# Attention probabilities weighed for two slots at a time, expert tiles split over two slots, small projections moved to even slots

## The chip, the cores and the metric

The kernel runs on one core of one Trainium2 chip. The metric is device time in microseconds (us). The engines: PE multiplies matrices, DVE reduces and combines, ACT applies functions, POOL does elementwise work and indirect DMAs, SP issues most DMAs. Each has its own in-order queue; they meet at semaphores.

## The reference

One transformer block on x of shape 8 x 512 x 128: layer norm, then differential attention (8 heads, two softmax maps each, of which the second is subtracted) and a mixture of experts (one shared expert and the best two of eight), both added to x.

```python
xn = layernorm(x)
# attention: qs, ks: b, s, 8 heads, 2 maps, 8;  vs: b, s, 8 heads, 16
scores = einsum('bqhif,bkhif->ibhqk', qs, ks) * 8 ** -0.5
atts = softmax(scores);  att = atts[0] - diff_weight * atts[1]
o = einsum('bhqk,bkhe->bqhe', att, vs)
attn = ((rmsnorm(o) * norm_w) @ Wo.T + bo) * (1 - diff_weight)
# experts, width 256
gates = sigmoid(xn @ Wg);  w = top-2 gates, divided by their sum
shared = silu(xn @ Ws1) * (xn @ Ws3) @ Ws2
routed = sum over the two experts e of w_e * (silu(xn @ We1) * (xn @ We3)) @ We2
out = x + attn + (shared + routed) / 3
```

## The kernel before

All engines run one loop over slots, from -11 to 133. Slots 0 to 127 are the attention: each batch has 16 slots (s = slot % 16; four groups of four head maps, four tiles of 128 keys), and a slot has four steps k = 0 to 3. In a step PE makes one score tile for the exp (`score_exp`, transposed scores, into bank ST) and one for the row maximum of the slot 11 further on (`score_max`, into bank S); the two use different halves of the array's rows. DVE reduces the second (`row_max`), ACT takes the exp of the first (`exp_tile`, into `probs`, a ring of NP = 8 tiles, two slots). The row maxima are turned (`max_parts` on DVE, `do_mT` on PE, `copy_m` on ACT) and laid by four DMAs (`lay_m` on SP) into rows of `qop` that `score_exp` multiplies in; it waits for them at s = 0 and s = 8.

At k = 1 PE weighs the slot before (`weigh`: eight matmuls, four tiles of probabilities times v, in four column groups, accumulated in bank O over four slots). Behind it stands `other(slot)`: by s, transposes of the result (`do_oT`), of the normalised rows (`do_nT`), of the maxima (`do_mT`), the output projection (`do_proj`), and the projections of later batches (`do_q`, `do_k`, `do_v`), all into bank F[2]. The engines that empty it do so at k = 1 (ACT) or k = 2 (DVE: `residue_q`, `residue_k`, `add_proj`).

Expert work is cut in 55 tiles of 256 tokens: 16 of the shared expert (tokens in place) and 39 routed ones, whose rows POOL scatters into DRAM by expert (`scatter`, 64 indirect DMAs), SP loads (`load_tile`, three slots ahead), PE transposes (`do_xsT`, at k = 1 of the tile's slot) and ACT copies (`copy_xsT`). `up(j, 0)` and `up(j, 1)`, four matmuls each as the trace counts them, make the two halves of the hidden layer in F[0] and F[1] at k = 3 of the tile's slot. In the next slot ACT takes tanh, DVE forms `gate_u` at k = 0 and `gate_hid` at k = 1, each behind that step's row maximum, and at k = 3 PE runs `down`, into F[2]. `TILE_AT` says in which slot each tile stands: the shared ones in slots 10, 12, ... 40, the routed ones from 43 to 114, about every 1.87 slots. Routing (`route`) runs on DVE and POOL in slots 10 to 18. `claim` makes PE wait until the last user of an F bank is done. Slots 119 and on load the experts' results and combine them.

The order of PE's work in a slot, where it stands in the code:

## Time and profile before

| | us |
|---|---|
| median of 3 runs | 683.49 (681.16 to 685.84) |
| the profiled execution | 682.44 |
| its span, first to last instruction | 680.5 |
| mean granted clock of PE | 0.948 |
| PE busy | 625.5 |
| DVE busy | 479.4 |
| ACT busy | 401.4 |
| POOL busy | 243.7 |

The profile is of one execution. Busy times are of the engine's instructions; a matmul's end is modelled, so PE's blocks are best measured from the start of one to the start of the next. In the rows below, L992 is `score_max`, L1011 `score_exp`, L1025 `weigh`, L1043 `do_xsT`, L1059 `up`, L1071 `down`, L750 `row_max`, L772 `gate_u`, L781 `gate_hid`, L805 `squares`, L818 `add_proj`, L255 `lay_m`, L410 `scatter`.

### The profile page before, as it was taken

To read this page: it belongs to the slowest core of one execution; us is meant where nothing else is said; L and a number is where in the kernel's file an instruction comes from. 1 tells how busy PE (TensorE), PEld (TensorE's weight loads), DVE (VectorE), ACT (ScalarE), POOL (GpSimd) and SP (SyncE) were. 2 spreads that over 40 slices of the span, in tenths; PEclk is the share of its full clock that TensorE was granted. 3 is DMA by queue.
4 is the path that set the end of the run, shared out by engine and by line. 5 is a ranking of instruction groups with operands and counts; after the bars stand their busy time and mean duration, and the time that the engine had idled before them with its cause. 6 is when DMAs were issued, how large, how long until landed. Compare 5 with 4: busy or idle time off the path is not lost.

```text
span 680.5 us, 11161 instructions
## 1 busy us (share of the span) xinstructions
PE 625.5 (92%) x3570; PEld 329.9 (48%) x3570; DVE 479.4 (70%) x1025; ACT 401.4 (59%) x782; POOL 243.7 (36%) x328
## 2 busy tenths in 40 slices
PE   6798989999999999999999989999999989999894
PEld 5344444555455545555455445555545445555332
DVE  6897566788777876677666676667676766677274
ACT  3005564565656656666666566666666656666772
POOL 7304450257667850233133321333233223323211
PEclk9657798999999999999999899999999999999997
DMA  4619149021313123152423314243242422210292
GB/s 116 189 55 165 16 101 151 3 67 44 102 40 111 48 77 113 41 171 71 115 86 105 107 45 133 82 117 104 68 121 75 138 75 72 85 50 13 69 254 63
DMA packets 54754, 62.26 MB, mean 91 GB/s; under 512 B 7048, under 2 KB 38792, under 8 KB 54696
## 3 DMA queue, kind: packets, MB, share of 16 engines
q1 hardware_dynamic: 49832, 51.68, 28.7%
q0 software_dynamic: 4544, 9.35, 4.3%
q10 hardware_dynamic: 320, 0.52, 0.3%
q8 instruction: 29, 0.48, 0.3%
q14 instruction: 29, 0.24, 0.1%
HBM read 27.50 MB, written 16.59 MB: 65 GB/s over the span
## 4 chain that ended last, share of the span: by engine, by line
PE 70%; DVE 16%; issue 7%; ACT 3%; DMA 1%; POOL 1%; SPq 1%; DVEq 0%; ACTq 0%
PE F L1059 16%; PE O L1025 15%; PE ST L1011 13%; PE F L1071 9%; DVE rowmax L750 6%; PE S L992 6%; DVE hid L781 4%; DVE ub L772 3%; PE F L931 2%; PE F L979 1%; PE F L963 1%; PE F L922 1%; PE F L1043 1%; PE ST L992 1%; PE F L926 1%
## 5 line engine op out<-in xcount | busy, mean ns | idle before, releaser
L750 DVE TENSOR_REDUCE rowmax<-S 128x1 f32<-128x512 f32 x490 | 323.8, 683 | 164.2 <-PE S L992 163.5
L586 ACT ACTIVATE probs<-ST 128x512 f32<-128x512 f32 x490 | 265.8, 595 | 82.3 <-PE ST L1011 78.7
L992 PE MATMUL S<-kop,qop 62*128 62x512 f32 x490 | 198.1, 477 | 7.7 <-DMA kop<-kparts 3.0
L1011 PE MATMUL ST<-qop,kop 64*128 64x512 f32 x490 | 182.5, 451 | 8.5 <-ACT probs L586 5.5
L1025 PE MATMUL O<-probs,vop 128*32 128x512 f32 x1024 | 151.5, 625 | 0.1
L421 POOL DMA_INDIRECT yt<-ysb,xst x78 | 76.6, 982 | 123.4 <-DMA yt<-ysb,xst 109.6
L1011 PEld LDWEIGHTS ST<-qop,kop 64*128 64x128 f32 x490 | 74.3, 188 | 79.7 <-issue 37.6
L992 PEld LDWEIGHTS S<-kop,qop 62*128 62x128 f32 x490 | 81.2, 192 | 26.1 <-DVE rowmax L750 21.5
L380 POOL TENSOR_SCALAR o_inv<-o_inv,ndw 128x8 f32<-128x8 f32 x32 | 10.2, 319 | 202.1 <-DVE o_inv L796 201.9
L1059 PE MATMUL F<-xsT,wrt_all 128*128 128x256 f32 x312 | 76.6, 389 | 2.2 <-ACT xsT L567 1.3
L410 POOL DMA_INDIRECT xs<-xn,slot_i x64 | 62.2, 971 | 25.4 <-DVE rowmax L750 16.4
L1059 PEld LDWEIGHTS F<-xsT,wrt_all 128*128 128x128 f32 x312 | 56.2, 190 | 21.4 <-ACT xsT L567 15.5
L1071 PE MATMUL F<-wrt_all,hid 128*128 128x128 f32 x312 | 44.4, 285 | 12.7 <-DVE hid L781 5.8
L1071 PEld LDWEIGHTS F<-wrt_all,hid 128*128 128x128 f32 x312 | 37.8, 191 | 25.6 <-ACT o_all L554 6.3
L1025 PEld LDWEIGHTS O<-probs,vop 128*32 128x32 f32 x1024 | 23.0, 109 | 50.8 <-issue 39.4
L573 ACT ACTIVATE tb<-F 128x512 f32<-128x512 f32 x55 | 32.8, 597 | 15.3 <-PE F L1059 14.9
L781 DVE TENSOR_TENSOR hid<-F,ub 128x512 f32<-128x512 f32 x55 | 37.5, 682 | 0.0
L772 DVE SCALAR_TENSOR_TENSOR ub<-tb,F 128x512 f32<-128x512 f32 x55 | 37.3, 678 | 0.0
L579 ACT ACTIVATE ysb<-F 128x256 f32<-128x256 f32 x39 | 15.0, 384 | 31.2 <-PE F L1071 31.2
L1059 PE MATMUL F<-xT,wsh 128*128 128x256 f32 x128 | 31.9, 392 | 0.0
L554 ACT ACTIVATE o_all<-F 128x272 f32<-128x272 f32 x32 | 12.7, 398 | 27.3 <-PE F L963 27.3
L963 PEld LDWEIGHTS F<-ident,oT 128*128 128x128 f32 x128 | 13.7, 143 | 28.5 <-issue 27.6
(141 smaller groups left out, 563.6 us busy)
## 6 DMA issues: line engine op xcount, KB each, us to landing
wrt_all<-in_wexp SPq DMA_DIRECT2D x39, 384.0 KB, 3.1
qop<-qparts SPq DMA_DIRECT2D x64, 128.0 KB
kop<-kparts SPq DMA_DIRECT2D x60, 128.0 KB
xs<-xst SPq DMA_DIRECT2D x13, 387.0 KB, 9.6
xst<-xs SPq DMA_DIRECT2D x39, 129.0 KB, 2.9
base<-in_x SPq DMA_DIRECT2D x8, 256.0 KB, 3.7
xn<-yt SPq DMA_DIRECT2D x8, 256.0 KB, 5.0
out_x<-base SPq DMA_DIRECT2D x8, 256.0 KB, 2.8
```

The lines of the kernel that those rows point to most:

```text
L410: G.indirect_dma_start(xs[:, :], bass.IndirectOffsetOnAxis(ap=slot_i[:, k, i:i + 1], axis=0), xn[:, i, :], None).then_inc(s_sc, 16)
L421: G.indirect_dma_start(yt[:, :], bass.IndirectOffsetOnAxis(ap=xst[r % NX][:, i, D:W].bitcast(i32), axis=0), ysb[r % 2][:, i, :], None).the ...
L573: A(tb[j % 2][:, :, :].rearrange("p c t -> p (c t)"), F[0][:, :], ACT.Tanh, scale=0.5).then_inc(s_th, 1)
L586: A(probs[:, n % NP, :], st_bank(n)[:, :], ACT.Exp, scale=SCALE).then_inc(s_p, 1)
L750: V.reduce_max(rowmax[hf][:, 1 - k % 2, q // 2 % HC, (2 * q + k // 2) % QT:(2 * q + k // 2) % QT + 1], s_bank(n)[:, :], AX).then_inc(s_mx, 1)
L772: V.scalar_tensor_tensor(out=ub[j % 2][:, :, :].rearrange("p c t -> p (c t)"), in0=tb[j % 2][:, :, :].rearrange("p c t -> p (c t)"), scala ...
L781: V.tensor_tensor(hid[j % 2][:, :, :].rearrange("p c t -> p (c t)"), F[1][:, :], ub[j % 2][:, :, :].rearrange("p c t -> p (c t)"), ALU.mul ...
L992: mm(s_bank(n)[:, :], qop[b % 2][at:at + TERMS, c, t * P:(t + 1) * P], kop[b % 2][at:at + TERMS, c, :], start=True, stop=True, tile_positi ...
L1011: mm(st_bank(n)[:, :], kop[b % 2][at:at + BAND, c, t * P:(t + 1) * P], qop[b % 2][at:at + BAND, c, :], start=True, stop=True, tile_positio ...
L1025: last = mm(O[VW * j:VW * (j + 1), :], vop[b % 2][:, t, (4 * g + j) // MAPS, :], probs[:, n % NP, :], start=(t == 0), stop=(t == QT - 1), ...
L1059: last = mm(bank[:, c * TOK:(c + 1) * TOK], weights(j)[:, at:at + P], tokens(j), start=True, stop=True)
L1071: last = mm(bank[:, i * P:(i + 1) * P], hid[j % 2][:, c, i * P:(i + 1) * P], weights(j)[:, 2 * FF + c * P:2 * FF + (c + 1) * P], start=(c ...
```

## The change

- `weigh` runs at even slots only, for the two slots before; `probs` holds 12 tiles (three slots), and `exp_tile` waits for the weighing of slot - 3.
- Every tile stands at an even slot: routed ones at 38, 40, ... 114, shared ones at 10, ... 36 and at 116 and 118. `up(j, 0)` stays at k = 3 of the tile's slot, `up(j, 1)` comes at k = 1 of the next.
- `other` and the ACT copies behind it, and the layer norm's transposes and gate matmuls, are at k = 3 of even slots (`rest`), behind `up(j, 0)`, and at k = 1 of odd ones, behind `up(j, 1)`. q, k and v move from s = 7, 8, 10 to s = 8, 10, 12; `residue_q`, `residue_k` and `add_proj` to k = 3; `lay_half` of the first half from s = 9 to s = 11.
- `do_xsT` and `copy_xsT` come in the slot before the tile's, at k = 3, ahead of `down` of the tile before.
- tanh, `gate_u` and `gate_hid` work in place in `hid`; `tb` and `ub` go.
- POOL scatters four row sets in a slot instead of three.

```diff
     LN_EPS, RMS_EPS = 1e-5, 2.0 ** -23
-    VW, NP = 32, 8
+    VW, NP = 32, 12
     TOK = 256
...
     RT_TILES = BATCH * SEQ * TOPK // TOK + E - 1
...
     LEAD = 11
-    SH_AT = [10 + 2 * i for i in range(SH_TILES)]
-    RT_AT = [43 + 71 * r // (RT_TILES - 1) for r in range(RT_TILES)]
-    TILE_AT = SH_AT + RT_AT
+    RT_AT = [38 + 2 * r for r in range(RT_TILES)]
+    SH_AT = [at for at in range(10, SLOTS, 2) if at not in RT_AT][:SH_TILES]
+    TILE_AT = sorted(SH_AT + RT_AT)
     LOAD_Y0 = RT_AT[-1] + 5
...
     LN_AT = [None, None, 0, 1, 3, 4, 6, 7]
...
     def routed(j):
-        return j - SH_TILES if j is not None and j >= SH_TILES else None
+        return RT_AT.index(TILE_AT[j]) if j is not None and TILE_AT[j] in RT_AT else None
     def shared(j):
-        return j if j is not None and j < SH_TILES else None
+        return SH_AT.index(TILE_AT[j]) if j is not None and TILE_AT[j] in SH_AT else None
+
+    def tile_of(r):
+        return TILE_AT.index(RT_AT[r])
+
+    def rest(slot):
+        return 3 if slot >= 0 and slot % 2 == 0 else 1
...
         return LN_AT.index(slot) if slot in LN_AT else None
...
         xsT = [sb(f"xsT{i}", [P, TOK]) for i in range(2)]
-        tb = [sb(f"tb{i}", [P, FC, TOK]) for i in range(2)]
-        ub = [sb(f"ub{i}", [P, FC, TOK]) for i in range(2)]
         hid = [sb(f"hid{i}", [P, FC, TOK]) for i in range(2)]
...
                 if r >= NW:
-                    sp.wait_ge(s_y, SH_TILES + r - NW + 1)
+                    sp.wait_ge(s_y, tile_of(r - NW) + 1)
                 sp.dma_start(wrt[r % NW][:, :], wexp[bass.ds(e, 1), :, :].rearrange("e p f -> (e p) f")).then_inc(s_wl[r % NW], 16)
...
                     sp.wait_ge(s_sc, 16 * TOPK * NT)
...
                     lay_half(b + 1, 1)
-                if s == 9 and 1 <= b + 2 < BATCH:
+                if s == 11 and 1 <= b + 2 < BATCH:
                     if b >= 0:
...
                     lay_half(b + 2, 0)
...
                 if slot >= SCAT0:
-                    for i in range(3):
+                    for i in range(4):
                         if scat < TOPK * NT:
...
                             scatter(scat)
...
                 if r >= 2:
-                    act.wait_ge(s_h3, SH_TILES + r - 1)
+                    act.wait_ge(s_h3, tile_of(r - 2) + 1)
                 A(xsT[r % 2][:, :], F[0][:, 0:TOK], ACT.Copy).then_inc(s_xtc, 1)
...
                 if j >= 2:
-                    act.wait_ge(s_u, j - 1)
-                A(tb[j % 2][:, :, :].rearrange("p c t -> p (c t)"), F[0][:, :], ACT.Tanh, scale=0.5).then_inc(s_th, 1)
+                    act.wait_ge(s_y, j - 1)
+                A(hid[j % 2][:, :, :].rearrange("p c t -> p (c t)"), F[0][:, :], ACT.Tanh, scale=0.5).then_inc(s_th, 1)
             def copy_y(r):
-                act.wait_ge(s_y, SH_TILES + r + 1)
+                act.wait_ge(s_y, tile_of(r) + 1)
                 if r >= 2:
...
                 A(ysb[r % 2][:, :, :].rearrange("p s d -> p (s d)"), F[2][:, 0:TOK], ACT.Copy).then_inc(s_yc, 1)
...
                 if n >= NP:
-                    act.wait_ge(s_av, slot - 1)
+                    act.wait_ge(s_av, slot - 2)
                 A(probs[:, n % NP, :], st_bank(n)[:, :], ACT.Exp, scale=SCALE).then_inc(s_p, 1)
...
             def gate_exp(b0, b1, bank):
...
                         exp_tile(slot, k)
-                    if k == 1:
+                    if k == rest(slot):
                         if s % 4 == 0 and slot >= 4 and slot <= SLOTS:
...
                         if s == 1 and b >= 1:
...
                             copy_m(2 * (b + 1))
-                        if s == 7 and 1 <= b + 2 < BATCH:
-                            copy_q(b + 2)
-                        if s == 8 and 1 <= b + 2 < BATCH:
-                            copy_k(b + 2)
-                        if s == 10 and 0 <= b + 1 < BATCH:
-                            copy_v(b + 1)
                         x = norm_at(slot - 2)
...
                             copy_xT(x)
-                        r = routed(tile_at(slot))
+                        if s == 8 and 1 <= b + 2 < BATCH:
+                            copy_q(b + 2)
+                        if s == 10 and 1 <= b + 2 < BATCH:
+                            copy_k(b + 2)
+                        if s == 12 and 0 <= b + 1 < BATCH:
+                            copy_v(b + 1)
+                    if k == 1 and slot == PREFIX_AT:
+                        copy_prefix()
+                    if k == 3:
+                        r = routed(tile_at(slot + 1))
                         if r is not None:
                             copy_xsT(r)
-                        if slot == PREFIX_AT:
-                            copy_prefix()
...
         def _(dve):
...
                 dve.wait_ge(s_th, j + 1)
-                if j >= 2:
-                    dve.wait_ge(s_hid, j - 1)
-                V.scalar_tensor_tensor(out=ub[j % 2][:, :, :].rearrange("p c t -> p (c t)"),
-                                       in0=tb[j % 2][:, :, :].rearrange("p c t -> p (c t)"), scalar=1.0, in1=F[0][:, :],
+                V.scalar_tensor_tensor(out=hid[j % 2][:, :, :].rearrange("p c t -> p (c t)"),
+                                       in0=hid[j % 2][:, :, :].rearrange("p c t -> p (c t)"), scalar=1.0, in1=F[0][:, :],
                                        op0=ALU.add, op1=ALU.mult).then_inc(s_u, 1)
...
                 dve.wait_ge(s_h3, j + 1)
-                if j >= 2:
-                    dve.wait_ge(s_y, j - 1)
                 V.tensor_tensor(hid[j % 2][:, :, :].rearrange("p c t -> p (c t)"), F[1][:, :],
-                                ub[j % 2][:, :, :].rearrange("p c t -> p (c t)"), ALU.mult).then_inc(s_hid, 1)
+                                hid[j % 2][:, :, :].rearrange("p c t -> p (c t)"), ALU.mult).then_inc(s_hid, 1)
...
                 dve.wait_ge(s_y, j + 1)
...
                             inverse(b, (s - 5) // 4)
-                        if s == 7 and 1 <= b + 2 < BATCH:
+                    if k == 3:
+                        if s == 8 and 1 <= b + 2 < BATCH:
                             residue_q(b + 2)
-                        if s == 8 and 1 <= b + 2 < BATCH:
+                        if s == 10 and 1 <= b + 2 < BATCH:
                             residue_k(b + 2)
...
                             add_proj(b - 1, b == BATCH)
-                    if k == 3:
                         if slot in COMBINE_AT:
...
                     do_mT(2 * (b + 1))
-                if s == 7 and 1 <= b + 2 < BATCH:
+                if s == 8 and 1 <= b + 2 < BATCH:
                     do_q(b + 2)
-                if s == 8 and 1 <= b + 2 < BATCH:
+                if s == 10 and 1 <= b + 2 < BATCH:
                     do_k(b + 2)
-                if s == 10 and 0 <= b + 1 < BATCH:
+                if s == 12 and 0 <= b + 1 < BATCH:
                     do_v(b + 1)
...
             pe.wait_ge(s_idb, 2)
...
                     if k == 1:
-                        if 1 <= slot <= SLOTS:
+                        if 2 <= slot <= SLOTS and slot % 2 == 0:
+                            weigh(slot - 2)
                             weigh(slot - 1)
-                        other(slot)
+                        if slot == PREFIX_AT:
+                            do_prefix()
+                    j = tile_at(slot)
+                    if j is not None and k == 3:
+                        up(j, 0)
+                    j = tile_at(slot - 1)
+                    if j is not None and k == 1:
+                        up(j, 1)
+                    if k == rest(slot):
                         x = norm_at(slot - 2)
...
                             do_xT(x)
-                        if slot == PREFIX_AT:
-                            do_prefix()
-                        r = routed(tile_at(slot))
+                        other(slot)
+                    if k == 3:
+                        r = routed(tile_at(slot + 1))
                         if r is not None:
                             do_xsT(r)
-                    if k == 3:
                         j = tile_at(slot - 1)
...
                             down(j)
-                        j = tile_at(slot)
-                        if j is not None:
-                            up(j, 0)
-                            up(j, 1)
...
 def kernel(**inputs):
```

## Rows read from the trace of the kernel before

**Rows 1.** The page: busy time, share of the span, instructions; one group's row.

```profile
PE 625.5 (92%) x3570; PEld 329.9 (48%) x3570; DVE 479.4 (70%) x1025; ACT 401.4 (59%) x782; POOL 243.7 (36%) x328
...
L410 POOL DMA_INDIRECT xs<-xn,slot_i x64 | 62.2, 971 | 25.4 <-DVE rowmax L750 16.4
```

**Rows 2.** The page: the chain that ended last, by engine.

```profile
PE 70%; DVE 16%; issue 7%; ACT 3%; DMA 1%; POOL 1%; SPq 1%; DVEq 0%; ACTq 0%
```

**Rows 3.** Busy time by stretch: length, each engine's busy us (instructions), clock, DMA.

```profile
52.80:106.70 53.90, 48.72 (x240) 24.64 (x240) 34.53 (x105) 29.41 (x59) 25.50 (x39) 0.80 0.56 106
106.70:139.40 32.70, 30.67 (x166) 16.41 (x166) 26.73 (x59) 17.75 (x33) 6.42 (x11) 0.95 0.45 55
139.40:242.30 102.90, 99.23 (x597) 53.89 (x596) 82.26 (x173) 63.34 (x118) 70.95 (x87) 1.00 0.22 69
187.70:215.10 27.40, 26.48 (x161) 14.27 (x160) 20.50 (x38) 16.65 (x31) 19.59 (x25) 1.00 0.15 48
242.30:629.20 386.90, 367.08 (x2209) 197.53 (x2208) 268.45 (x513) 251.34 (x496) 111.67 (x146) 1.00 0.30 90
300.34:309.55 9.21, 9.19 (x55) 4.76 (x54) 7.61 (x20) 6.20 (x12) 4.78 (x6) 1.00 0.24 72
453.10:462.07 8.97, 8.72 (x55) 4.68 (x54) 6.26 (x11) 6.48 (x13) 1.27 (x2) 1.00 0.67 198
```

**Rows 4.** Timeline, PE: start us, us, engine line op count [idle before, releaser]; slots 80, 81, 57.

```profile
453.10 0.50 PE L1011 MATMUL ST<-qop,kop 64*128 64x512 f32 x1
...
453.77 0.16 PEld L1025 LDWEIGHTS O<-probs,vop 128*32 128x32 f32 x8 [0.37 <-issue]
...
453.77 1.07 PE L1025 MATMUL O<-probs,vop 128*32 128x512 f32 x8
454.77 0.44 PE L1043 MATMUL F<-ident,xst 128*128 128x128 f32 x2
...
455.92 1.97 PE L1059 MATMUL F<-xsT,wrt_all 128*128 128x256 f32 x8
457.82 0.49 PE L1011 MATMUL ST<-qop,kop 64*128 64x512 f32 x1
...
461.01 1.13 PE L1071 MATMUL F<-wrt_all,hid 128*128 128x128 f32 x8 [0.20 <-DVE hid L781]
...
339.43 1.13 PE L1071 MATMUL F<-wrt_all,hid 128*128 128x128 f32 x8
340.40 1.89 PE L1059 MATMUL F<-xsT,wrt_all 128*128 128x256 f32 x8
```

**Rows 5.** Timeline, DVE, slot 81.

```profile
458.38 0.69 DVE L750 TENSOR_REDUCE rowmax<-S 128x1 f32<-128x512 f32 x1 [1.39 <-PE S L992]
458.99 0.68 DVE L772 SCALAR_TENSOR_TENSOR ub<-tb,F 128x512 f32<-128x512 f32 x1
459.58 0.69 DVE L750 TENSOR_REDUCE rowmax<-S 128x1 f32<-128x512 f32 x1
460.19 0.68 DVE L781 TENSOR_TENSOR hid<-F,ub 128x512 f32<-128x512 f32 x1
```

**Rows 6.** Timeline, DVE, slots 50 and 52.

```profile
303.55 0.28 DVE L805 CUSTOM_DVE_ANT_0 sq<-o_n 128x128 f32<-128x128 f32 x1
...
304.96 0.68 DVE L750 TENSOR_REDUCE rowmax<-S 128x1 f32<-128x512 f32 x1
...
313.70 1.12 DVE L818 SCALAR_TENSOR_TENSOR base<-F,o_ss,base 128x128 f32<-128x128 f32 x4
```

**Rows 7.** Timeline, SP's and PE's rows about slots 120 and 8.

```profile
639.52 2.50 SPq L255 DMA_DIRECT2D qop<-mrows  x4
...
643.37 0.50 PE L1011 MATMUL ST<-qop,kop 64*128 64x512 f32 x2 [1.39 <-DMA qop<-mrows]
...
87.33 2.54 SPq L255 DMA_DIRECT2D qop<-mrows  x4
...
93.62 0.47 PE L1011 MATMUL ST<-qop,kop 64*128 64x512 f32 x1 [0.65 <-ACT probs L586]
```

## The prediction

> **What bounds the kernel now.** I read the engine shares first: PE is busy 92% of the span, DVE 70% [rows 1]. The chain that ended last is 70% PE and 16% DVE [rows 2], so PE sets the pace and DVE comes in at certain points. Then the stages [rows 3]: slots 16 to 37 take 102.9 us, slots 38 to 115 (the 39 routed tiles and two shared ones) 386.9 us, at the full clock; only the start, slots 0 to 9, has a mean clock of 0.80. Then the timeline of one pair of slots, 80 and 81, with a routed tile [rows 4], which shows PE as a string of blocks. From a block's start to the next one's: four score matmuls 0.67 (453.10 to 453.77), one slot's weighing 1.00, transposes of the tile's rows and four score matmuls 1.15, `up` 1.90 (455.92 to 457.82); in the odd slot score, weighing, oT, score, and `down` at 461.01, for which the row names hid. The pair takes 8.97 [rows 3].
>
> Why 461.01: DVE's four instructions of the odd slot go in order at a pitch of 0.60 [rows 5]: row max at 458.38 (0.56 behind the score block's start), ub, row max, hid, end 460.87, and `down` starts 0.14 later. So an odd slot cannot start `down` earlier than **3.20** behind its own start, whatever PE does in between. I use 3.20, and 0.16 from the end of a row max to the matmul that reuses its bank.
>
> **The change, part by part.**
>
> *Blocks.* `up` in two halves: a `down` that `up` follows takes 0.97 to the next block (339.43 to 340.40), against 1.06 (461.01 to the pair's end); an `up` behind `down` lasts 1.89, one behind a score block 1.97 [rows 4]. So entering a full-array block costs about 0.10 and leaving it 0.09. A half is 4 of 8 matmuls: 0.86 + 0.20 = 1.06, two halves 2.12, 0.2 more than now. Work put directly behind a half saves the crossing: proj, v, q or k add 0.86 to 0.90, a set of four transposes 0.44.
> Two weighings in one piece: the trace has none. One is eight matmuls in two passes; its block is 1.00, of which 0.09 is leaving. Bounds: 1.82 (no crossing at all) and 2.00 (nothing saved). I take 1.90: one leaving saved.
> The bigger edits of storage (tb, ub dropped, probs 12 deep, `copy_xsT` at k=3 of the slot before) cost nothing: probs[n%12] is free since the weighing of slot-3 is over, and ACT is busy under two thirds of the stage of slots 38 to 115 [rows 3]. Four scatters a slot instead of three are 4 x 0.97 = 3.9 us of POOL [rows 1] in a slot of about 4.8 and hold `unpack` up by 1.0 at most; the squares that wait for it start 3.7 into the slot. They end at slot 33, ahead of the loads for slot 38. The transposes of tile rows now stand in the odd slot, in front of `down`, in the wait for hid: hidden while that wait is there, 0.3 when it isn't.
>
> *A pair after the change.* Even slot: score 0.67 + weighings 1.90 + score 0.67 + half 1.06 = **4.30**, more if `other` has work there: 4.74 with mT, 5.16 with q or k, 5.20 with proj or v. Odd slot: score 0.67, half 1.06 (1.50 with oT or nT), score, transposes, `down`. Its second row max ends 2.45 in, so the score block ends at 2.94, transposes 0.28, `down` 0.99: **4.21**. Pair 0/1 (numbers of slots within a batch): 8.51 where it was 8.97.
> What follows for each pair of a batch, where DVE is late:
> - 2/3: four squares with their sums hold DVE 1.41 (303.55 to 304.96 [rows 6]). Only 1.06 of `up` now lies behind them, not 1.92, so the row max of k=3 ends 1.53 into the odd slot; its score block ends at 2.02 (now 1.16) and the slot takes 5.46. Pair 9.76 (now 9.21 [rows 3]).
> - 4/5: add_proj (four, pitch 0.26 [rows 6]) moves behind proj at the end of the even slot, so the odd slot's first row max starts at 1.14, hid ends 3.84. 5.20 + 4.98 = 10.18.
> - 6/7 and 14/15: 4.74 + 4.28 = 9.02; but mT is now at k=3. copy_m ends 0.70 into the odd slot and lay_m's four DMAs follow. From the first of these issues to the first score that needs them is 3.85 (639.52 to 643.37, the row names this DMA) [rows 7]. That makes 4.74 + 0.72 + 3.85 = **9.31**: 0.3 of new waiting. Behind lay_m SP has the loads of the tile three slots on: about 1.2 later and still 5 us early.
> - 8/9 and 10/11: q and k with their residues (0.68, on DVE, behind an ACT copy of 0.60) at the end of an even slot push the first row max to 1.35 and hid's end to 3.84: 5.16 + 4.99 = 10.15 each. lay_half moves to s=11 and is needed ten slots on: free (SP needs some 5 us for its eight issues, and the loads behind it have as much to spare).
> - 12/13: v and its copy delay tanh slightly: 5.20 + 4.40 = 9.60.
> Sum of a batch with routed tiles: 8.51+9.76+10.18+9.31+10.15+10.15+9.60+9.31 = **76.97**. With shared tiles (no transposes, `down` 1.06) the same way: **77.1**.
>
> *Stages, against [rows 3].*
> - Slots 38 to 115: first five pairs 48.5, three batches 230.9, batch 6 without q and k 73.7, pairs 112 and 114 18.3: 371.4 against 386.9, **-15.5**. It holds 39 tiles instead of 41, which is near half of it.
> - Slots 16 to 37: 77.1 + 28.4 + about 1 for routing steps on DVE = 106.5 against 102.9, **+3.6**. Here there are no tile-row transposes to hide, and q now stood in an odd slot's wait.
> - Slots 10 to 15: 29.2 against 27.4 for the same three pairs of a later batch, and 32.7 with the first batch's extras of 5.3, which I keep: **+1.8**.
> - Slots 116 to the end: two tiles (slots 116, 118) more: 18.1 against 14.2 (629.2 to 643.4, [rows 7]), +3.9; against it, in the four pairs of slots 120 to 127, which hold only exps and weighings, a weighing no longer waits in each slot for the exp issued just ahead of it: I take 0.3 a pair, -1.2: **+2.7**.
> - Slots 0 to 9: now PE runs eight score matmuls in a row, paced by DVE (34.5 busy of 53.9), then does its other work while DVE is idle. In pairs with blocks between, they overlap: DVE's load is some 38 (40 row maxes at 0.60, six layer norms of about 2.2, a few small ones), PE's 33 at full clock, more at the low one. Against it, lay_m at slot 7 comes half a slot later. Bounds -10 and +2; I take **-4**.
> Sum: -15.5+3.6+1.8+2.7-4 = -11.4. The profiled execution is 682.4 (span 680.5 plus 1.9 around it), the median of the runs 683.5. 682.4 - 11.4 = **671**.
>
> **A rule that speaks against a term.** In the weighing block all eight weight loads stand in its first 0.16 us [rows 4]: the second pass's loads ran while the first pass's matmuls, begun at once, were streaming. The Trainium skill, page "TensorE: Matmul & The Clock Gate", Part 3 (The mechanism), says that weight loads overlap with running matmuls only when the row group differs; the weighing uses all rows. By that rule a second weighing could not preload, and a pair of weighings would be 2.00 or a little more. The row shows overlap within one weighing, not between two. The sum by the row's bound is 671, by the rule 677.
>
> **Rivals.**
> - Weighings in one piece save nothing (2.00 and a load of 0.11): 0.1 to 0.2 in each of the 53 pairs of slots 10 to 115, +5 to +11: **677**. For it: no row shows two in a row.
> - The start gains fully (-10) and the weighings take 1.82: **661**.
> - The waits swallow it: an odd slot is 4.2 with little PE work in it (3.20 + 1.0) and every 0.2 that DVE is later than I count costs 59 x 0.2 = 12: **682**, no change. For it: DVE already sets `down`. Against: hid's time is counted from a measured pitch.
> - Slower: the mask rows land late. At slot 8 the first score came 6.3 behind lay_m's first issue (87.33 to 93.62, with the fill DMAs queued behind it [rows 7]; the exp that the row names was long done). If it takes 2.45 more than 3.85 in all 13 places from slot 24 to 120: +32, **703**. It turns to over 1% slower from 1.5 us each. Against: the other place in [rows 7] has 3.85, and the fills are issued by slot 14.
>
> **How the numbers follow.** Forecast 671 (665 to 676) 0.50; weighings save nothing 0.15; full gain 0.12; no change 0.13; slower 0.10. About 1% is what a measurement of this kernel tells from no change: faster is below 676.7. That is 0.50, 0.12 and a third of the first rival: 0.67. Same: 0.23. Slower: 0.10. The range reaches from 657 (the full gain and 0.07 per pair more) to 684 (no change with its own error).
>
> **What would show it.** Two weighings 1.90; halves 1.06; even plain slots 4.3 and odd ones 4.2, with `down` 3.2 to 3.3 into the slot; slot 2 of a batch followed by an odd slot of 5.4; PE waiting on mask rows by 0.3 at s=0 and s=8; slots 38 to 115 in 371, slots 16 to 37 in 106. Wrong if even slots show waits before the second score block, or if the mask rows' wait is over 1 us.

## The result and the profile after

| | before | after |
|---|---|---|
| median of the timed runs, us | 683.49 (17 runs, 677.82 to 687.64) | 689.35 (17 runs, 683.90 to 693.60) |
| ratio to before, with 95% interval | | 1.0082 (1.0053 to 1.0111) |
| profiled execution, us | 682.44 | 692.08 |
| its span | 680.5 | 690.2 |
| mean granted clock of PE | 0.948 | 0.928 |

The changed kernel is 0.8% slower, where 671 (657 to 684) was forecast. The profiled execution (692.08) is one of the slower ones: three of the 17 took 684.0 at a mean clock of 0.937, so the stages below, which add up to 9.7 more than before, overstate the median's 5.9. Ratios compare executions in the fast state alone, each set with executions of the kernel before in the same session; this leaves out one execution of experiment 8. From the page of the changed kernel come the engines' shares (they answer to [rows 1]), the granted clock in 40 slices, the chain by engine (to [rows 2]) and the row maxes' group (busy us and mean ns of one, then the idle time before them and what ended most of it).

```profile
PE 625.9 (91%) x3570; PEld 339.5 (49%) x3570; DVE 480.2 (70%) x1025; ACT 394.0 (57%) x782; POOL 243.8 (35%) x328
...
PEclk9555899999999789999999999999999999999877
...
PE 66%; DVE 12%; DMA 5%; SPq 5%; ACT 4%; issue 4%; POOL 2%; DVEq 0%; ACTq 0%
...
L755 DVE TENSOR_REDUCE rowmax<-S 128x1 f32<-128x512 f32 x490 | 321.2, 682 | 132.8 <-PE S L993 131.3
```

The totals hardly move: PE was busy 625.5 and is busy 625.9, DVE 479.4 and 480.2. The counts of their instructions are the same (3570 and 1025), so neither has more to do. In the last row DVE stands idle for PE's scores by 131.3 in all, so DVE is not full, it is only late in places. What changed is where PE stands idle and at which clock it goes on, and the clock row points at two places: slices 14 and 15 (about 224 to 259 us), with 7 and 8, and the last three, with 8, 7 and 7. The same row of the kernel before:

```profile
PEclk9657798999999999999999899999999999999997
```

It has 9 at both places but for the last slice. The stages show them. These are the windows of the changed kernel, in the columns of [rows 3]: slots 0 to 9, 10 to 15, 16 to 37, 38 to 115, 116 to the end; then the pair 80/81, slot 35, slots 116 to 119, slots 120 to 125.

```profile
54.18:104.63 50.45, 46.66 (x231) 23.83 (x231) 34.45 (x105) 28.10 (x58) 25.49 (x39) 0.76 0.58 98
104.63:138.60 33.97, 31.52 (x167) 16.63 (x167) 27.81 (x62) 17.84 (x34) 6.41 (x11) 0.95 0.40 72
138.60:256.57 117.97, 102.12 (x598) 56.39 (x599) 82.23 (x172) 62.17 (x119) 75.42 (x92) 0.94 0.23 73
256.57:629.71 373.14, 359.65 (x2173) 200.03 (x2172) 265.00 (x507) 245.81 (x493) 107.02 (x141) 1.00 0.30 90
629.71:690.20 60.49, 44.67 (x237) 19.12 (x236) 28.88 (x99) 30.76 (x61) 9.73 (x16) 0.82 0.38 109
...
459.77:468.27 8.50, 8.50 (x54) 4.89 (x54) 6.26 (x11) 6.05 (x13) 1.64 (x3) 1.00 0.78 201
...
228.91:246.40 17.49, 6.63 (x27) 4.20 (x26) 5.73 (x16) 3.26 (x6) 8.40 (x11) 0.61 0.21 65
...
629.71:647.73 18.02, 15.96 (x102) 9.10 (x101) 7.60 (x19) 11.27 (x22) 3.97 (x6) 1.00 0.06 17
647.73:668.50 20.77, 17.28 (x80) 5.22 (x82) 9.25 (x33) 12.60 (x26) 1.76 (x3) 0.75 0.83 234
```

And the one window of the kernel before that [rows 3] lacks, its slots 120 to 125:

```profile
643.37:659.69 16.32, 16.25 (x81) 5.19 (x82) 9.30 (x33) 12.96 (x26) 1.54 (x3) 1.00 0.89 251
```

| stage | before | forecast change | measured change | miss |
|---|---|---|---|---|
| ahead of slot 0 | 52.80 | 0 | +1.4 | +1.4 |
| slots 0 to 9 | 53.90 | -4 | -3.5 | +0.5 |
| slots 10 to 15 | 32.70 | +1.8 | +1.3 | -0.5 |
| slots 16 to 37 | 102.90 | +3.6 | +15.1 | +11.5 |
| slots 38 to 115 | 386.90 | -15.5 | -13.8 | +1.7 |
| slot 116 to the end | 51.30 | +2.7 | +9.2 | +6.5 |

The misses add up to 21.1, which is what lies between the profiled execution's span (690.2) and the forecast span (671 less 1.9 around it). Two stages hold 18 of them.

**The steady part went as forecast.** The timeline of PE for the pair 80/81 of the changed kernel (start, duration, what; the score blocks merged to their first row), to be laid beside [rows 4]:

```profile
459.77 0.49 PE L1012 MATMUL ST<-qop,kop 64*128 64x512 f32 x1 [0.26 <-DMA qop<-mrows]
...
460.44 1.92 PE L1026 MATMUL O<-probs,vop 128*32 128x512 f32 x16
462.30 0.49 PE L1012 MATMUL ST<-qop,kop 64*128 64x512 f32 x1
...
462.96 1.13 PE L1060 MATMUL F<-xsT,wrt_all 128*128 128x256 f32 x4
464.02 0.49 PE L1012 MATMUL ST<-qop,kop 64*128 64x512 f32 x1
...
467.23 1.11 PE L1072 MATMUL F<-wrt_all,hid 128*128 128x128 f32 x8
468.27 0.50 PE L1012 MATMUL ST<-qop,kop 64*128 64x512 f32 x1
```

Two weighings take 460.44 to 462.30 = 1.86 (forecast 1.90), a half of `up` before a score block 462.96 to 464.02 = 1.06 (1.06), the even slot 4.25 (4.30), the odd one 4.25 (4.21), `down` starts 3.21 into the odd slot (3.20). The bracket of the first row is the mask rows' DMA, 0.26 late at s=0 (0.3). In the ten places of slots 40 to 112 this wait is 0.26 to 0.58, but for one:

```profile
611.60 0.50 PE L1012 MATMUL ST<-qop,kop 64*128 64x512 f32 x1 [1.12 <-DMA qop<-mrows]
```

**Slot 35.** Three timelines of the changed kernel around 228 to 242 us, each of one engine. POOL:

```profile
228.18 0.96 POOL L414 DMA_INDIRECT xs<-xn,slot_i  x1 [0.31 <-issue]
229.45 0.96 POOL L414 DMA_INDIRECT xs<-xn,slot_i  x1 [0.30 <-issue]
...
235.75 0.96 POOL L414 DMA_INDIRECT xs<-xn,slot_i  x1 [0.30 <-issue]
236.75 0.31 POOL L384 TENSOR_SCALAR o_inv<-o_inv,ndw 128x8 f32<-128x8 f32 x1
...
237.84 0.46 POOL L393 TENSOR_TENSOR o_n<-o_sc 128x128 f32<-128x128 f32 x1
```

DVE:

```profile
238.34 0.29 DVE L806 CUSTOM_DVE_ANT_0 sq<-o_n 128x128 f32<-128x128 f32 x1 [9.90 <-POOL o_n L393]
```

PE:

```profile
229.24 0.39 PE L1012 MATMUL ST<-qop,kop 64*128 64x512 f32 x1
240.49 0.79 PE L993 MATMUL S<-kop,qop 62*128 62x512 f32 x1 [10.86 <-DVE rowmax L755]
...
241.21 2.07 PE L1060 MATMUL F<-xT,wsh 128*128 128x256 f32 x4
```

Read from PE backwards: it waited 10.86 for a row max; the row max stood on DVE behind the squares, which had waited 9.90 for o_n; o_n is the end of `unpack` (L384, L393), due at slot 34, and POOL reached it at 236.75, straight behind the last of its scatters. The scatters start 1.27 apart (228.18, 229.45), though each is busy for 0.96. Then PE pays once more: the half of `up` lasts 2.07 where it lasts 1.13 at the full clock; the granted clock is 0.5 from 231.8 to 245.4. The slot took 17.49 with 6.63 of work on PE.

**The end.** Timeline of PE, changed kernel, slots 120 and 121:

```profile
648.16 3.61 PE L1026 MATMUL O<-probs,vop 128*32 128x512 f32 x16
...
653.95 0.63 PE L964 MATMUL F<-ident,oT 128*128 128x128 f32 x4 [1.52 <-ACT oT L551]
```

The same sixteen matmuls that took 1.92 in slot 80 take 3.61 at half the clock, and PE waits 1.52 for ACT's copy of O, which now stands at k=3, behind the exps of k=2 and k=3. Slots 120 to 125 took 20.77 at a mean clock of 0.75, before 16.32 at 1.00.

### The profile page after: what moved, and what is told of

Its sections match the earlier page's. It is cut to its first block, busy times and chain, and to the rows that moved or that the text cites. A ratio compares the mean times of both kernels' runs of the same rounds, so it can differ in the third digit from the quotient of the medians.

```text
span 690.2 us, 11104 instructions
## 1 busy us (share of the span) xinstructions
PE 625.9 (91%) x3570; PEld 339.5 (49%) x3570; DVE 480.2 (70%) x1025; ACT 394.0 (57%) x782; POOL 243.8 (35%) x328
## 4 chain that ended last, share of the span: by engine, by line
PE 66%; DVE 12%; DMA 5%; SPq 5%; ACT 4%; issue 4%; POOL 2%; DVEq 0%; ACTq 0%
PE O L1026 19%; PE ST L1012 12%; PE F L1060 10%; PE S L993 7%; PE F L1072 6%; DVE rowmax L755 5%; DMA qop<-mrows 5%; SPq L259 4%; PE F L1044 2%; POOL xs L414 1%; ACT mrows L542 1%; DVE sq L806 1%; DVE hid L775 1%; PE F L932 1%; PE F L955 1%
## 5 line engine op out<-in xcount | busy, mean ns | idle before, releaser
L755 DVE TENSOR_REDUCE rowmax<-S 128x1 f32<-128x512 f32 x490 | 321.2, 682 | 132.8 <-PE S L993 131.3
L1012 PE MATMUL ST<-qop,kop 64*128 64x512 f32 x490 | 188.3, 461 | 11.3 <-DMA qop<-mrows 9.7
L1026 PE MATMUL O<-probs,vop 128*32 128x512 f32 x1024 | 136.2, 651 | 0.0
L425 POOL DMA_INDIRECT yt<-ysb,xst x78 | 76.9, 985 | 126.7 <-DMA yt<-ysb,xst 96.9
L1060 PE MATMUL F<-xsT,wrt_all 128*128 128x256 f32 x312 | 88.2, 406 | 0.0
L384 POOL TENSOR_SCALAR o_inv<-o_inv,ndw 128x8 f32<-128x8 f32 x32 | 10.2, 319 | 213.5 <-DVE o_inv L797 213.4
L1026 PEld LDWEIGHTS O<-probs,vop 128*32 128x32 f32 x1024 | 28.5, 115 | 64.8 <-issue 48.0
L775 DVE SCALAR_TENSOR_TENSOR hid<-hid,F 128x512 f32<-128x512 f32 x55 | 37.5, 681 | 4.9 <-ACT hid L577 4.9
L782 DVE TENSOR_TENSOR hid<-F,hid 128x512 f32<-128x512 f32 x55 | 37.5, 683 | 1.2 <-PE F L1060 1.2
L1060 PE MATMUL F<-xT,wsh 128*128 128x256 f32 x128 | 37.1, 414 | 0.0
L577 ACT ACTIVATE hid<-F 128x512 f32<-128x512 f32 x55 | 32.7, 594 | 1.8 <-PE F L1060 1.8
L1060 PEld LDWEIGHTS F<-xT,wsh 128*128 128x128 f32 x128 | 22.2, 194 | 13.1 <-issue 10.8
L364 POOL TENSOR_TENSOR rstd<-ve,half 128x4 f32<-128x4 f32 x8 | 8.2, 1021 | 48.0 <-DVE ve L669 47.8
```

What stands on the lines that cost most here:

```text
L425: G.indirect_dma_start(yt[:, :], bass.IndirectOffsetOnAxis(ap=xst[r % NX][:, i, D:W].bitcast(i32), axis=0), ysb[r % 2][:, i, :], None).the ...
L577: A(hid[j % 2][:, :, :].rearrange("p c t -> p (c t)"), F[0][:, :], ACT.Tanh, scale=0.5).then_inc(s_th, 1)
L755: V.reduce_max(rowmax[hf][:, 1 - k % 2, q // 2 % HC, (2 * q + k // 2) % QT:(2 * q + k // 2) % QT + 1], s_bank(n)[:, :], AX).then_inc(s_mx, 1)
L775: V.scalar_tensor_tensor(out=hid[j % 2][:, :, :].rearrange("p c t -> p (c t)"), in0=hid[j % 2][:, :, :].rearrange("p c t -> p (c t)"), sca ...
L782: V.tensor_tensor(hid[j % 2][:, :, :].rearrange("p c t -> p (c t)"), F[1][:, :], hid[j % 2][:, :, :].rearrange("p c t -> p (c t)"), ALU.mu ...
L1012: mm(st_bank(n)[:, :], kop[b % 2][at:at + BAND, c, t * P:(t + 1) * P], qop[b % 2][at:at + BAND, c, :], start=True, stop=True, tile_positio ...
```

## The experiments

**1. The old kernel with four scatters a slot.** The theory: POOL's backlog made slot 35. The rival: it is something of the new order of slots, such as the earlier loads of the routed tiles.

```diff
                 if slot >= SCAT0:
-                    for i in range(3):
+                    for i in range(4):
```

> The kernel before with one edit: POOL issues four scatters a slot instead of three. Theory A (POOL's queue): one scatter takes 1.26 us from start to start in the changed kernel's trace (0.96 plus 0.30 to the next), so 16 slots hold 80.6 us of scatters and 6.8 us of unpacks and rms against some 77 us of slots; the unpack at slot 34 comes about 10 us late, the squares on DVE and everything behind them wait, as in the changed kernel: slot 35 about 15 us instead of 4.6, and the whole run 10 to 14 us slower than before. Theory B (the stall at slot 35 comes from the earlier loads of routed tiles, SP's wait at slot 35): routed tiles still begin at slot 43 here, so no stall and the time of the kernel before, 683.

Measured: 696.95, ratio 1.0215 (1.0160 to 1.0269). Slot 35 took 18.81. Of this kernel's timelines, PE's wait and POOL's two rows ahead of it:

```profile
241.07 0.79 PE L992 MATMUL S<-kop,qop 62*128 62x512 f32 x1 [12.64 <-DVE rowmax L750]
```

```profile
236.33 0.96 POOL L410 DMA_INDIRECT xs<-xn,slot_i  x1 [0.30 <-issue]
237.33 0.32 POOL L380 TENSOR_SCALAR o_inv<-o_inv,ndw 128x8 f32<-128x8 f32 x1
```

What follows: one figure changed in the old kernel gives the same wait (12.64 against 10.86) at the same slot, with the same work of POOL ahead of it. The cause of slot 35 is the scatter count, shown. It costs about 2% by itself, with the clock low from 230.9 to 244.6.

**2. The changed kernel with three and four scatters in turn.**

```diff
-                    for i in range(4):
+                    for i in range(3 + slot % 2):
```

> The changed kernel with seven scatters in two slots instead of eight. They then need 8.8 us of POOL and unpack 0.7 in the mean, against 9.5 to 10 us of slots. Theory A (POOL's queue): the stall in slot 35 (12.9 us with its low clock) shrinks to under 2; as the last scatter lands at about slot 37, the first routed rows may come 1 to 2 us late: the whole run 676 to 680. Theory B (the early loads make the stall): it stays, 689, since tile 38's load is issued no earlier and later work is the same.

Measured: 682.39, ratio 0.9993 (0.9963 to 1.0022), so 0.9% less than the changed kernel. The window of slot 35:

```profile
226.90:237.20 10.30, 6.50 (x26) 4.10 (x25) 5.73 (x16) 3.26 (x6) 8.52 (x11) 0.67 0.13 43
```

The slot shrinks from 17.49 to 10.30, but by the expectation under 2 of wait should have been left, and it is 4.9 more than the 5.4 of a slot without it (3.80 of idle PE, the rest work at the low clock). The time missed its 676 to 680, too. Seven scatters in two slots are 7 x 1.26 = 8.8, and with POOL's other work (about 6.5 over the sixteen slots, so 0.8 in two) they fill the 9.6 of two slots wholly, with nothing left to catch up. The direction is right, my allowance for POOL was again too small.

**3. One weighing a slot in the tail only.** The theory: pairs of weighings and the copies at k=3 let the clock fall in slots 120 to 127.

```diff
+    PAIRS = 118
     def rest(slot):
-        return 3 if slot >= 0 and slot % 2 == 0 else 1
+        return 3 if 0 <= slot <= PAIRS and slot % 2 == 0 else 1
...
-                        if 2 <= slot <= SLOTS and slot % 2 == 0:
+                        if slot > PAIRS:
+                            if slot <= SLOTS:
+                                weigh(slot - 1)
+                        elif slot >= 2 and slot % 2 == 0:
                             weigh(slot - 2)
                             weigh(slot - 1)
```

> The changed kernel, but from slot 119 on one slot is weighed at a time, at k=1 of each slot, and the copies stand at k=1 there, as before the change. Theory (tail): weighing in pairs lets PE stand idle for 2 us or more between bursts at slots 120 to 127, its granted clock falls to 0.5 there in four of the 3.4 us stretches of the trace, and a pair of weighings takes 3.5 instead of 1.9. With single weighings the clock stays full, slots 120 to 127 take 2.65 each as before, and the run is 5 to 7 us faster than the changed kernel: 683. Rival: the tail is longer because of the two shared tiles at slots 116 and 118 and of ACT's work alone: then under 2 us of gain, 688.

Measured: 687.77, ratio 1.0069 (1.0024 to 1.0113). The window of slot 116 to the end:

```profile
628.77:684.67 55.90, 44.65 (x237) 19.08 (x236) 28.96 (x99) 31.31 (x61) 9.53 (x16) 0.91 0.42 118
```

In the profiled execution the tail is 55.90 against 60.49, and slots 120 to 125 take 16.3 at the full clock, as before the change. The timed ratio moved by 0.13% only (1.0082 to 1.0069), inside both intervals, and the median is the rival's 688. The profile supports the theory (slots 120 to 125 are as short as before although two tiles stand in slots 116 and 118), the times don't confirm it: inconclusive on how often the low clock is met.

**4. The small projections at k=1 in every slot.** This undoes that part of the change alone.

```diff
     def rest(slot):
-        return 3 if slot >= 0 and slot % 2 == 0 else 1
+        return 1
```
(and the residues and add_proj on DVE from k=3 to k=2)

> The changed kernel with all small projections, transposes and copies at k=1 in even slots too (directly behind the two weighings), and residue_q, residue_k and add_proj at k=2, as they stood before. Theory (what a late piece costs in an odd slot): the mask rows come in time (pairs 6/7 and 14/15 at 9.0 instead of 9.3 to 9.6), the residues no longer delay the odd slot's row maxima (8/9 and 10/11 at 9.6 instead of 10.14), pair 12/13 0.1 longer, 4/5 as it is: 1.7 to 2.0 less for 16 slots, some 9 us after slot 36; before it POOL's backlog takes the gain away. The run at 679 to 681. Rival (position doesn't matter, the sum of PE's blocks does): the blocks behind the weighings cost 0.1 more each, so the run is 0 to 4 us slower than the changed kernel.

Measured: 686.79, ratio 1.0059 (1.0025 to 1.0093). Windows of slots 0 to 9 and 38 to 115:

```profile
54.13:115.68 61.55, 57.97 (x230) 30.89 (x230) 33.93 (x105) 29.13 (x58) 25.63 (x39) 0.61 0.55 85
...
268.41:635.79 367.38, 360.45 (x2173) 197.07 (x2173) 264.12 (x507) 246.43 (x493) 107.28 (x140) 1.00 0.31 91
```

Opposite signs: the steady part gains 5.8 (pair 14/15 takes 9.05 instead of 9.30 to 9.62, so the mask rows' wait is gone; 10/11 takes 9.64 instead of 10.14), and slots 0 to 9 lose 11.1, at a mean clock of 0.61 instead of 0.76. The loss at the start was not expected, and with it the 679 to 681 of the whole was missed. So k=3 is right for the start and wrong for the rest: the move behind `up(j, 0)` cost the steady part more than it saved in crossings (12/13 and 4/5 are 0.2 longer here).

**5. The changed kernel with POOL given time.** Routed tiles begin at slot 40 instead of 38, which gives POOL two more slots, and only four slots scatter four.

```diff
-    RT_AT = [38 + 2 * r for r in range(RT_TILES)]
+    RT_AT = [40 + 2 * r for r in range(RT_TILES)]
...
-    LOAD_Y0 = RT_AT[-1] + 5
-    COMBINE_AT = [LOAD_Y0 + 2 + b for b in range(BATCH - 1)]
+    LOAD_Y0 = RT_AT[-1] + 4
+    COMBINE_AT = [LOAD_Y0 + 1 + b for b in range(BATCH - 1)]
...
-                    for i in range(4):
+                    for i in range(4 if slot in (19, 23, 27, 31) else 3):
```

> The changed kernel with POOL's backlog taken away: three scatters a slot, four at slots 19, 23, 27 and 31 (64 by slot 37), and routed tiles at slots 40 to 116 instead of 38 to 114 (one shared tile comes back to slot 38); the loads and combines at the end stand where they stood. Theory A (the backlog of eight scatters in two slots made the stall of slot 35): slot 35 takes 5.4 like slot 51, no low clock there, and the run is 12 us faster than the changed kernel: 677. Rival: something else at slot 35 (the first routed tile's load or wait, now two slots later) stalls, at slot 37: 685 or more.

Measured: 678.00, ratio 0.9965 (0.9929 to 1.0002); the profiled execution 673.84. Windows of slots 34 and 35, and of slots 120 to 125:

```profile
224.25:233.87 9.62, 8.75 (x54) 4.65 (x53) 8.07 (x21) 5.32 (x10) 8.15 (x10) 1.00 0.13 43
...
635.69:651.50 15.81, 12.32 (x80) 4.77 (x82) 9.34 (x33) 12.59 (x26) 1.76 (x3) 1.00 0.75 212
```

The wait is gone (slot 35 takes 5.37) and by the ratios 1.2% with it, about 8 us (12.1 in slots 16 to 37 of the profiles). This is about the kernel that the prediction thought it was costing, and its median is 7 above the 671; the profiled execution is the fastest of ten. So with the backlog gone the ratio shows 0.35% less, which is not clear of no change, where 1.8% was forecast. The second row matters for the tail: pairs and copies at k=3 are still there, and the two waits of 1.52 too, yet the clock stays at 1.00 and the six slots take 15.81. So the order of work in the tail is worth -0.5 against 16.32, and the 5.0 from 15.81 to 20.77 are the clock, which doesn't fall in each execution. (The loads of the experts' results begin one slot later here; PE's order in these slots is the same.)

**6. The fifth with the projections at k=1 from slot 10 on.**

```diff
     def rest(slot):
-        return 3 if slot >= 0 and slot % 2 == 0 else 1
+        return 3 if 0 <= slot < 10 and slot % 2 == 0 else 1
```
(residues and add_proj at k=2 from slot 10)

> As the run without the backlog, and from slot 10 on the small projections and copies at k=1 of even slots too, the residues and add_proj at k=2; slots 0 to 9 keep the changed kernel's order, since with everything at k=1 they took 10 us more. Expected from the earlier run's pairs of slots (6/7 and 14/15 9.05, 8/9 9.9, 10/11 9.65): 1.3 less for 16 slots, 8 us; and in slots 120 to 127 pairs of 4.5 to 5.0 at the full clock instead of 6.1 to 7.6: 8 us. Together 677 minus 16: 661. Rival: the full clock in that run's tail was chance: then 669.

Measured: 665.54, ratio 0.9802 (0.9723 to 0.9880). That lies between the expected 661 and the rival's 669. By the ratios it takes 1.6% off the fifth, about 11 us: the gains of the fourth in the steady part and in the tail (slots 120 to 125 in 14.49 at a clock of 1.00), without its loss in slots 0 to 9.

**7. The changed kernel with `up` in one piece.** Both halves at k=3 of the even slot; a single execution.

```diff
                         up(j, 0)
-                    j = tile_at(slot - 1)
-                    if j is not None and k == 1:
                         up(j, 1)
```

> The changed kernel with the expert tile's up undivided, both halves at k=3 of the even slot (two slots still weighed in one piece). Theory (an odd slot has a floor of 4.2 us, set by DVE's row maxima and the two gates, not by PE's work in it): the even slot grows by 0.86 and the odd one stays, except in pair 2/3 where the squares are now covered: pair 0/1 9.35 instead of 8.5, some 6 us more in 16 slots, the run 35 to 40 us slower than the changed kernel: 725 to 730. Rival (PE's sum of blocks decides, one crossing less): 0.2 less in each of 55 pairs, 679.

Measured: 735.28. The window of a pair 0/1:

```profile
491.60:500.98 9.38, 9.05 (x56) 4.95 (x56) 6.27 (x11) 6.05 (x13) 1.26 (x2) 1.00 0.76 212
```

The pair takes 9.38 (5.11 + 4.27) instead of 8.50. Without the half the odd slot is no shorter than with it: 4.27 against 4.25. It has a floor that PE's work doesn't set; the timeline names DVE's row max for a wait of 0.33, 2.5 into the odd slot, and `down` starts 3.22 in, so the floor is DVE's row of four with hid at its end. The half in this odd slot is therefore free, and taking it away costs its full length in the even one. The whole is 46 slower than the changed kernel, where 35 to 40 was expected: 36.2 in slots 38 to 115, and 11.5 in slots 10 to 37, where the clock fell too (0.90 in slots 16 to 37).

**8. The changed kernel with one weighing in each slot.** The theory: the piece of two saves 0.14 but strips the odd slot of work that its floor covers, so undoing it gains wherever DVE is late.

```diff
-                        if 2 <= slot <= SLOTS and slot % 2 == 0:
-                            weigh(slot - 2)
+                        if 1 <= slot <= SLOTS:
                             weigh(slot - 1)
```

> The changed kernel with every slot weighed by itself, at k=1 of the next slot; all else as changed (halves of up, positions, scatters). Two weighings in one piece take 1.86 in the changed kernel's trace, two single ones 2.00. Theory A (PE's sum): 0.14 more in each of 59 pairs, less 5 us in the tail: 693. Theory B (the floor of the odd slot): one weighing moves into the odd slot, where PE waits for DVE anyway. Pair 0/1 then is 3.4 + 5.1 = 8.5 as now, but where DVE is late (4/5, 8/9, 10/11) or the mask rows are (6/7, 14/15) the odd slot's wait is filled: 9.4, 9.4, 9.25, 8.5, 8.5 instead of 10.2, 10.1, 10.1, 9.3 to 9.6, 9.3 to 9.6; 2/3 9.85 instead of 9.7. Some 4 less for 16 slots, 28 in all, and 5 in the tail: 657 to 665 with the stall at slot 35 still in it.

Measured: 664.07, ratio 0.9791 (0.9707 to 0.9876), by the ratios 2.9% or 20 us less than the changed kernel, and as expected. Windows of slots 38 to 115 and of slots 34 and 35:

```profile
248.53:602.15 353.62, 349.38 (x2173) 192.36 (x2172) 268.36 (x507) 242.97 (x493) 107.59 (x140) 1.00 0.31 95
...
212.26:239.14 26.88, 10.55 (x53) 5.30 (x52) 8.23 (x21) 5.32 (x10) 15.15 (x18) 0.68 0.19 61
```

Slots 38 to 115 take 19.5 less with the same 2173 matmuls; span less busy is 4.2 here and 13.5 in the changed kernel (a matmul's end is modelled, so the split of the 19.5 between idle and busy is rough). Slot 35 alone takes 23.49 here: POOL's scatters last as long as before, and the slots in which they should be done are shorter. Timeline of PE, slots 88 and 89 (s = 8, 9; starts of both slots and of the next, q and the odd slot's weighing):

```profile
476.19 0.50 PE L1012 MATMUL ST<-qop,kop 64*128 64x512 f32 x1
...
479.50 1.02 PE L923 MATMUL F<-xT,wqkvT 128*128 128x512 f32 x2
480.45 0.50 PE L1012 MATMUL ST<-qop,kop 64*128 64x512 f32 x1
...
481.12 1.06 PE L1026 MATMUL O<-probs,vop 128*32 128x512 f32 x8
...
485.55 0.50 PE L1012 MATMUL ST<-qop,kop 64*128 64x512 f32 x1
```

The odd slot takes 5.10 (480.45 to 485.55) and now holds a weighing; the even one takes 4.26 (476.19 to 480.45), where two weighings and q made it 5.16 by the forecast. The pair takes 9.36 instead of 10.13. Pairs by s, this kernel against the changed one:

| pair | 0/1 | 2/3 | 4/5 | 6/7 | 8/9 | 10/11 | 12/13 | 14/15 |
|---|---|---|---|---|---|---|---|---|
| changed | 8.50 | 9.69 | 10.18 | 9.30 to 9.60 | 10.13 | 10.14 | 9.61 | 9.30 to 9.62, once 10.18 |
| one weighing each | 8.50 | 9.83 | 9.39 | 8.64 | 9.36 | 9.28 | 9.39 | 8.64 |

Where DVE is in time (0/1) the two orders are equal: the pair of weighings saves 0.14, and the odd slot that it leaves behind holds about 0.19 of waiting for DVE. Where the odd slot is stretched by a late DVE (4/5, 8/9, 10/11) the weighing fills the stretch and the even slot is 0.85 shorter. At 6/7 and 14/15 the even slot, at whose end the maxima are turned, is shorter and the odd slot behind it longer (4.80), and PE finds the mask rows there: its timeline has no wait for them between slots 1 and 119.

**9. The fifth with one weighing in each slot.** The edits of 5 and 8 together.

> Both corrections together: each slot weighed by itself and no backlog of scatters (three a slot, four at slots 19, 23, 27, 31; routed tiles at 40 to 116). In the run with single weighings slot 35 took 23.5 us instead of the 6.4 of slot 51, since POOL's scatters last as long while the slots got shorter. If both causes are independent that wait goes: 17 less than that run, 645 to 648. Rival (POOL falls behind again, since 16 slots now are 73 us against 72 of scatters and unpacks): part of the wait stays, 650 to 655.

Measured: 650.38, ratio 0.9516 (0.9474 to 0.9558), the fastest of all: 4.8% below the kernel before. The window of slot 35:

```profile
219.01:230.11 11.10, 8.28 (x35) 4.32 (x34) 5.67 (x16) 3.26 (x6) 7.54 (x10) 0.69 0.11 36
```

The steady stage is as in 8 (353.63). Slot 35 is back at 11.10: the slots are shorter and POOL's load is the same, so the backlog returns in part. This was the slower of the two cases expected.

**10. The old kernel with the weighings in pairs, and nothing else.** With `probs` 12 deep and hid worked on in place, as in the change.

```diff
-                        if 1 <= slot <= SLOTS:
+                        if 2 <= slot <= SLOTS and slot % 2 == 0:
+                            weigh(slot - 2)
                             weigh(slot - 1)
```

> The kernel before with only the weighing changed: two slots in one piece at even slots (probs of 12 tiles, for which tanh and the gates work in place in hid so that it fits). Theory (a slot with the two gates has a floor of 4.2 us set by DVE; what is put in the other slot adds to the time): where tiles stand in even slots, as all shared ones do, the weighing leaves the odd slot, whose length stays at 4.26, and adds 0.86 to the even one: 9.38 instead of 8.52, some 13 us for the 16 shared tiles. Where a routed tile stands in an odd slot (near half of them) the weighing moves into the slot with the floor and 0.9 is gained; those about cancel. The tail, at the half clock, 4 to 5 us more. Together 15 to 20 more: 697 to 702. Rival (PE's sum): 0.14 less in each of 55 pairs, 676.

Measured: 721.58, ratio 1.0568 (1.0515 to 1.0622). The window of the shared pair 34/35:

```profile
243.18:252.55 9.37, 9.14 (x53) 4.83 (x52) 7.95 (x21) 5.43 (x10) 7.88 (x10) 1.00 0.14 45
```

This pair has the expected length (9.37; before it had 8.85, the 8.52 is of the pair 32/33), but the whole lost 38, not the 15 to 20 expected. By the profiles slots 10 to 15 lost 8.0 (mean clock 0.77, before 0.95), slots 16 to 37 12.7 (0.96, before 1.00) and slots 38 to 115 16.0, at a clock of 0.99. In the last stage gains and losses were to cancel. They do in pairs 0/1 (in batches 3 and 4: 9.82 and 8.54, before 8.96 and 9.33), but not in 4/5 (10.90 and 12.62, before 10.04 and 11.25) or 8/9 (12.57 and 12.77, before 11.73 and 11.91). How waits and clock divide the loss of the first two stages stays open.

**11. The old kernel with `up` split, and nothing else.**

```diff
                             weigh(slot - 1)
+                        j = tile_at(slot - 1)
+                        if j is not None:
+                            up(j, 1)
...
                             up(j, 0)
-                            up(j, 1)
```

> The kernel before with only up divided: up(j, 0) at k=3 of the tile's slot, up(j, 1) at k=1 of the next behind the weighing. Theory (floor): half of up, 1.06, moves into the slot whose length is set by the wait for the row maxima and the gates. A slot with 1.54 at its second score block (0.87 of waiting) hides nearly all of it: pair 9.45 becomes 8.8; one with oT hides less: 8.97 becomes 8.8; by pairs 0.15 to 0.65 less, 10 to 18 us together: 666 to 673. Rival (PE's sum): 0.2 more in each of 55 pairs, 694.

Measured: 682.19, ratio 0.9990 (0.9951 to 1.0028): no difference, where 666 to 673 was expected. Timeline of PE in an odd slot of this kernel, and below it DVE's last row:

```profile
447.95 0.49 PE L1011 MATMUL ST<-qop,kop 64*128 64x512 f32 x1
...
449.61 1.13 PE L1059 MATMUL F<-xsT,wrt_all 128*128 128x256 f32 x4
...
451.67 1.13 PE L1071 MATMUL F<-wrt_all,hid 128*128 128x128 f32 x8 [0.28 <-DVE hid L781]
```

```profile
450.83 0.69 DVE L781 TENSOR_TENSOR hid<-F,ub 128x512 f32<-128x512 f32 x1 [0.42 <-issue]
```

The half stands behind the weighing and ends 2.7 into the slot; hid needs it, so `down` starts 3.72 into the slot instead of 3.20. What the even slot saves the odd slot gives back in large part (this pair 9.21, before 9.46), and pairs with squares lose (82/83 10.15, before 9.21). The split alone is worth nothing. That it pays behind a weighing only together with work that can stand between it and `down` (the tile rows' transposes, the small projections) fits experiment 8, but is not shown: no run adds that work alone.

## Why the prediction was wrong, and where it was right

**"Four scatters a slot instead of three are 4 x 0.97 = 3.9 us of POOL": wrong, 11.5 of the 21.1.** 0.97 is the busy time of one. An in-order queue goes by the distance from start to start, which is 1.26 to 1.27: four are 5.05 in a slot of 4.8. From slot 18 on 64 scatters take 80.9 and the work between them, `unpack` and the rms steps above all, about 6.5 more, against 76.9 of the sixteen slots; the delay is carried from slot to slot until the last scatter, and slot 34's `unpack` stands behind all of them. "Hold `unpack` up by 1.0 at most" took the load of one slot for the queue. Experiment 1 shows it in the old kernel, 5 its absence in the new (slots 16 to 37 in 105.8, forecast 106.5).

**"a weighing no longer waits in each slot for the exp issued just ahead of it: I take 0.3 a pair, -1.2": wrong, together with the rest of the tail 6.5.** By experiment 5 the order of work gives -0.5 in slots 120 to 125, where -0.9 was counted. The large part is clock: 20.77 against 15.81 for the same order of PE's work. The prediction has no term for it, and none for ACT's copy of O at k=3; that is a 1.52 wait of PE, and experiment 6 without it takes 14.49. What decides whether the clock falls there in an execution is not settled. In the profiles of the kernels with pairs in the tail it is 0.75, 0.75, 0.85, 0.85 (after, 2, 7, 10) and 1.00 (4, 5, 6); in all six without pairs there (before, 1, 3, 8, 9, 11) it is 1.00. So no profile without pairs has the fall, and pairs alone don't bring it each time. Slots 116 to 119 were right (18.02, forecast 18.1).

**The account of the pairs: right.** Forecast and measured: 8.51 and 8.50, 9.76 and 9.69, 10.18 and 10.18, 9.31 and 9.30 to 9.60, 10.15 and 10.13, 10.15 and 10.14, 9.60 and 9.61, and for the last 9.31 and 9.30 to 9.62 (once 10.18). It rested on two things, the block lengths with their crossings, and the rule that an odd slot can't start `down` earlier than 3.20. The +1.7 of this stage is the mask rows, late by 0.26 to 0.58 and not 0.3 each time, and once by 1.12, at slot 112. There the prediction's own sign of being wrong (over 1 us) was met, in one place of ten. Of the -13.8 itself some 1.6 is chance: the profile before has a stretch at half the clock in this stage (384.7 to 388.1), and experiment 1 with the same code there takes 385.3. The rival of late mask rows (703) did not happen, so "slower" came by another way than the one that had its 0.10.

**The term of two weighings (1.90, measured 1.86): right, and the rule against it did not hold.** Timeline of PE's weight loads in slot 80:

```profile
460.44 0.16 PEld L1026 LDWEIGHTS O<-probs,vop 128*32 128x32 f32 x8 [0.37 <-issue]
460.90 0.13 PEld L1026 LDWEIGHTS O<-probs,vop 128*32 128x32 f32 x4 [0.30 <-ACT probs L590]
461.33 0.13 PEld L1026 LDWEIGHTS O<-probs,vop 128*32 128x32 f32 x4 [0.30 <-issue]
```

Of the second weighing's loads four stand at 460.90, while the first's passes stream until 461.3, and four at 461.33, with matmuls running without a gap until 462.30. The Trainium skill, page "TensorE: Matmul & The Clock Gate", Part 3 (The mechanism), lists as overlapping only loads whose row group differs, and all rows are used here; a sentence above that list it also lets a load go ahead of running matmuls when it goes to the background weight buffer, and no run here shows whether that is the case. The measurement decides against the list. By that rule the sum was 677; it is not where the time went.

**The start and slots 10 to 15: right** within 0.5 each, at the start with luck: slots 0 to 9 take 53.9 before and 51.9 and 54.7 in experiments 1 and 11, whose code is the same there, and 48.6 to 50.5 in the kernels that share the changed order, so one execution doesn't tell -4 from -2 or -5. The 1.4 ahead of slot 0 is of that kind too: this part lies between 52.8 and 55.2 in the profiles of all these kernels.

**What the prediction did not ask.** It priced the change as it stood and found a gain in the steady part, correctly; it didn't ask which part brings it. The runs do: the pairing of weighings, on its own a loss (10, and 8 in reverse, about 2.9%), the split on its own nothing (11), and the halves and projections beside a weighing in every slot 33.3 in slots 38 to 115 (386.90 to 353.62, experiment 8), less 3.7 for the two tiles that this stage gave to slots 116 to 119 (14.18 to 17.88). How these 29.6 divide between the halves, the projections' places and the tiles at even slots no run shows. The sentence "an odd slot is 4.2 with little PE work in it" stood in the rival of no change: it was the clue that the weighing belonged there.

## What to carry to other kernels

Price an in-order queue by the distance from start to start and by the sum of what it must do until a dated piece of work behind it, not by the busy time of one instruction in one slot. Put PE's work where PE waits for another engine anyway: merging two blocks saved 0.14 here, while the slot that it empties keeps its length. To a long stop of PE add the work behind it that runs at half the clock, here 4.9 us of it on a stop of 10.9.
